# One tile in 64 of every other ring block gathered row by row from the SyncE queue

### Which function is being tuned?

```python
def rgcn_conv(x, src, dst, edge_type, W, root, bias):
    x_src = x[src]
    msg = jnp.zeros((src.shape[0], W.shape[2]), x.dtype)
    for r in range(NUM_RELATIONS):
        msg = msg + jnp.where((edge_type == r)[:, None], x_src @ W[r], jnp.zeros((), x.dtype))
    cnt = jnp.zeros((num_nodes, NUM_RELATIONS), x.dtype).at[dst, edge_type].add(1.0)
    norm = 1.0 / jnp.maximum(cnt[dst, edge_type], 1.0)
    agg = jax.ops.segment_sum(msg * norm[:, None], dst, num_segments=num_nodes)
    return agg + x @ root + bias
```

### Which lines change?

One tile of 64 (the last, number 63) of ring places 1, 3, 5, 7, 9 and 11 is no longer gathered by POOL; fetch gets 63 as its count there. SP issues 128 DMAs of one table row each for it, to one partition each, after it has read the row numbers into registers, four to a load. The row numbers come by one more DMA a tile, of one column of idx1_d into one partition (row_idx, two halves), issued at the start of the gather before. ACT waits in addition for rows_in. SP's queue is put in a new order: in every turn it goes through the ring places b = 0 to 12; at an odd one it gathers, and after that, in all turns but the last, it waits for the rows that POOL brought to place b-1 (11 and 12 at the last) and reloads that place's indices. Turn 0 now stands ahead of the wait for started and of the root or x1 load.

```diff
+BY_SP = tuple(range(1, RING, 2))
...
+        row_idx = s.sb("row_idx", [1, 2, P], I32)
...
+        rows_in = [s.sem(f"rows_in{b}") for b in range(RING)]
+        row_idx_in, rows_claimed = s.sem("row_idx_in"), s.sem("rows_claimed")
+        by_pool = [SPAN - 1 if b in BY_SP else SPAN for b in range(RING)]
+        table_rows = NODES1 * RELS
...
+            def load_row_idx(n, half):
+                at = bass.ds(n * SPAN + SPAN - 1, 1) if not isinstance(n, int) else slice(
+                    n * SPAN + SPAN - 1, (n + 1) * SPAN)
+                sp.dma_start(row_idx[:, half, :], env.idx1_d[:, at].rearrange("q a -> a q")).then_inc(row_idx_in, 16)
+
+            def gather_rows(i, j, b):
+                loaded = i * len(BY_SP) + j + 1
+                sp.wait_ge(row_idx_in, 16 * loaded)
+                sp.sem_inc(rows_claimed, 1)
+                if b + 2 < RING:
+                    load_row_idx(i * RING + b + 2, (j + 1) % 2)
+                sp.wait_ge(free, i * RING + b + 1)
+                sp.sem_inc(rows_claimed, 1)
+                for c in range(P // 4):
+                    _, where = nc.values_load_multi_w_load_instructions(
+                        row_idx[0:1, j % 2, 4 * c:4 * c + 4], engines=[sp.engine], min_val=0, max_val=table_rows - 1)
+                    for q, v in enumerate(where):
+                        p = 4 * c + q
+                        sp.dma_start(rows[p:p + 1, b * SPAN + SPAN - 1, :], table[bass.ds(v, 1), :]
+                                     ).then_inc(rows_in[b], 16)
+
+            def turn(i, reload):
+                load_row_idx(i * RING + BY_SP[0], 0)
+                for b in range(RING):
+                    if b in BY_SP:
+                        gather_rows(i, BY_SP.index(b), b)
+                    if reload:
+                        for d in ((b - 1,) if 0 < b < RING - 1 else (b - 1, b) if b else ()):
+                            sp.wait_ge(landed[d], (i + 1) * (16 * by_pool[d]))
+                            load_idx((i + 1) * RING + d, d)
...
+            turn(0, True)
             sp.wait_ge(started, 1)
...
-            with sp.Fori(0, TURNS - 1) as i:
-                for b in range(RING):
-                    sp.wait_ge(landed[b], (i + 1) * (16 * SPAN))
-                    sp.dma_start(idx[:, b, :], env.idx1_d[:, bass.ds((i + 1) * RTILES + b * SPAN, SPAN)]
-                                 ).then_inc(idx_in[b], 16)
+            with sp.Fori(1, TURNS - 1) as i:
+                turn(i, True)
+            turn(TURNS - 1, False)
...
-                    fetch(pool, rows[:, b * SPAN:(b + 1) * SPAN], table, idx[:, b], SPAN, landed[b])
+                    fetch(pool, rows[:, b * SPAN:(b + 1) * SPAN], table, idx[:, b], by_pool[b], landed[b])
...
-                    act.wait_ge(landed[b], (i + 1) * (16 * SPAN))
+                    act.wait_ge(landed[b], (i + 1) * (16 * by_pool[b]))
+                    if b in BY_SP:
+                        act.wait_ge(rows_in[b], (i + 1) * (16 * P))
```

More of the change, by code:

```diff
@@ L998, in _, with load_idx @@
         def _(sp):
+            def load_idx(n, b):
+                at = bass.ds(n * SPAN, SPAN) if not isinstance(n, int) else slice(n * SPAN, (n + 1) * SPAN)
+                sp.dma_start(idx[:, b, :], env.idx1_d[:, at]).then_inc(idx_in[b], 16)
+            def load_row_idx(n, half):
[26 more added lines that the diff above has]
+                            load_idx((i + 1) * RING + d, d)
             for b in range(RING):
-                sp.dma_start(idx[:, b, :], env.idx1_d[:, b * SPAN:(b + 1) * SPAN]).then_inc(idx_in[b], 16)
+                load_idx(b, b)
             if norm:
```

### What does the profiler show before the change?

One profiled execution on the slowest core, in us unless ns is written; L12 is line 12 of the kernel. 1 busy time (PEld: TensorE's weight loads), 2 busy tenths in 40 slices (PEclk: granted clock), 3 DMA queues, 4 the chain that ended last, 5 costly groups with the idle time before them and its releaser, 6 DMA issues. The chain is left out here.

```text
span 18894.8 us, 198531 instructions
## 1 busy us (share of the span) xinstructions
PE 7735.9 (41%) x33299; PEld 6930.8 (37%) x33300; DVE 3706.3 (20%) x4254; ACT 2904.5 (15%) x13762; POOL 13516.1 (72%) x14217
## 2 busy tenths in 40 slices
PE   5443155434434334334335333434434434334333
PEld 2332144433334334334334333433433334334333
DVE  3225711111111111111112111111111111111113
ACT  2000111111111111111111111111111111111111
POOL 3772777777777777777773777777777777777774
PEclk8556555555555555555556555555555555555555
DMA  3212100000000000000002100000000000000001
GB/s 103 53 53 92 13 7 7 7 7 7 7 7 7 7 7 7 7 7 7 7 7 62 11 7 7 7 7 7 7 7 7 7 7 7 7 7 7 7 7 10
DMA packets 659321, 296.35 MB, mean 16 GB/s; under 512 B 351575, under 2 KB 628332, under 8 KB 657922
## 3 DMA queue, kind: packets, MB, share of 16 engines
q0 software_dynamic: 455680, 168.10, 8.2%
q1 hardware_dynamic: 202813, 124.51, 2.6%
q10 hardware_dynamic: 406, 0.09, 0.0%
HBM read 207.97 MB, written 87.17 MB: 16 GB/s over the span
## 5 line engine op out<-in xcount | busy, mean ns | idle before, releaser
L110 POOL DMA_INDIRECT l_rows<-table,l_idx x13312 | 12644.5, 950 | 4621.5 <-issue 4056.3
L1058 PE MATMUL l_ps<-l_rows,l_hot 128*128 x28160 | 6320.2, 375 | 146.5 <-issue 0.2
L1058 PEld LDWEIGHTS l_ps<-l_rows,l_hot 128*128 128x128 f32 x28160 | 6139.5, 330 | 471.2 <-issue 471.2
L1038 ACT ACTIVATE l_rows<-l_rows,all_big 128x16 f32<-128x16 f32 x13312 | 2662.4, 292 | 13550.8 <-DMA l_rows<-table,l_idx 13550.5
L1055 PE MATMUL l_ps<-l_zero 1*128 1x128 bf16 x1760 | 457.4, 260 | 9452.3 <-issue 9452.3
L1055 PEld LDWEIGHTS l_ps<-l_zero 1*128 1x128 bf16 x1760 | 175.3, 100 | 9590.6 <-issue 9590.6
L1091 DVE TENSOR_TENSOR all_big<-all_big,l_ps 128x128 f32 x1760 | 506.2, 288 | 13782.8 <-PE l_ps L1058 13782.8
L1097 DVE TENSOR_TENSOR l_hot<-l_ps,all_local 128x1024 f32<-128x1024 f32 x1760 | 2125.5, 1218 | 50.4 <-issue 49.8
L110 POOL DMA_INDIRECT s_rows<-table,s_idx x832 | 785.0, 944 | 317.9 <-issue 253.0
L559 PE MATMUL s_ps<-s_rows,s_hot 128*128 x1792 | 411.1, 421 | 0.0
L559 PEld LDWEIGHTS s_ps<-s_rows,s_hot 128*128 128x128 f32 x1792 | 379.9, 321 | 82.5 <-issue 82.0
(11 more groups left out here) (183 smaller groups left out, 1562.8 us busy)
## 6 DMA issues: line engine op xcount, KB each, us to landing
l_rows<-table,l_idx POOLq DMA_INDIRECT x13312, 2.3
table<-midt_out SPq DMA_DIRECT2D x49, 512.0 KB
table<-x1t_out SPq DMA_DIRECT2D x48, 512.0 KB, 2.6
table<-ed_out SPq DMA_DIRECT2D x48, 320.0 KB
s_rows<-table,s_idx POOLq DMA_INDIRECT x832, 2.6
idx_d<-ed_typ SPq DMA_DIRECT2D x2, 3328.0 KB, 10.1
l_idx<-idx_d SPq DMA_DIRECT2D x208, 32.0 KB, 1.8
ed_typ<-in_edge_type_dram SPq DMA_DIRECT2D x2, 2912.0 KB
```

The costliest lines, as they stand in the source:

```text
L110: pool.indirect_dma_start(out=out[:, j, :], out_offset=None, in_=table, in_offset=bass.IndirectOffsetOnAxis(ap=idx[:, j:j + 1], axis=0)).t ...
L1038: last = nc.scalar.activation(at, at, ACT.Copy, scale=env.big0[:, bass.ds((i * RING + b) * SPAN + j, 1)])
L1058: last = nc.tensor.matmul(sums[g % 2][:, bass.ds((v % GROUP) * FEAT, FEAT)], hot[:, g % 2, j, :], rows[:, bass.ds(v // GROUP, 1), :].rearr ...
```

### What were the times without the change?

| | |
|---|---|
| median of 3 runs | 18901.5 us (18842.48 to 18905.12) |
| the profiled execution's own time | 18896.57 us |
| its span, first to last instruction | 18894.8 us |
| work around the span | 1.8 us |
| mean granted TensorE clock | 0.519 of full speed |

### What was expected?

POOL's gathers, 1.248 us each, bound the kernel; 94 fewer on the path save 117.3 us and SP's work is hidden: 18896.6 - 117.3 = 18779.3, plus 4.9 to the runs' median gives 18784 us, range 18720 to 18905.

### Did it help?

Run time went down by 0.51%.

The changed kernel takes **18788.4 us** (median of 4 runs, 18786.42 to 18792.05) against 18903.3 of the kernel before on the same chip (median of 4, 18842.48 to 18909.19). The ratio of the runs is 0.9949, 95% interval 0.9929 to 0.9968; the ratio of the medians is 0.9939. The forecast was 18784, 0.62% less. A second set of runs of the same kernel, on another occasion, gave 18816.7 (6 runs) against 18929.0 (9 runs): ratio 0.9949, 0.9931 to 0.9968, and 0.9941 by the medians.

The account below looks back on a forecast made before the run.

Parts of the forecast that it names:

- What bounds the kernel: In the layers, POOL's gathers set the pace at 1.248 us each; 94 fewer on the path save 117.3 us.
- The layer's end: It hangs on block 101 and four PE spans of 60.2 us following without a gap; the last two blocks have slack.
- 47 and not 48 a layer: POOL loses 48 gathers a layer; the one in block 102 buys nothing, leaving 47 on the path.
- The price of a row: On SP, register load, making usable, address, issue and gaps sum to 0.87 us a row, 111 us a tile.
- The cover: SP's 111 us a tile fits into 158.5 us of POOL's gathers, so the added work costs nothing.
- the break-even's place: SP's turn becomes longer than POOL's 1030 us at 1.33 us a row.
- What was moved: On SP, index reloads up to 111 us later and root and x1 loads behind turn 0 cost nothing.
- The release in layer one: PE's first release comes at 2807.6; POOL asks for it 7.5 us sooner than before, and 28.7 us remain.
- The stuck DMA: The 37.7 us stall behind the root load moves to the second turn's row numbers; 149 stays under 158.5 us.
- Rival 1: SP's one-partition DMAs each hold the queue until landed, 1.8 us: 5.8 ms added, 24.6 ms; 10 in 100.
- my own worry: Semaphore writes land only after every earlier write of that DMA engine, POOL's among them; no row showed its cost.
- Rival 2: SP's rows slow POOL's gathers; 8.9 ns each erases the gain, 20 ns for two thirds gives 18958; 9 in 100.

Follow-up runs that it names:

- the kernel with all 13 places: The changed kernel with SP gathering tile 63 of all 13 ring places and row numbers not bounds-checked: 18680.5 us, ratio 0.9882.
- the first four experiments: Changed kernel, SP's rows in turn 0 alone: 18763.5 us; kernel before, last two blocks left out: 18928.1; changed kernel, nine places on SP: 18758.6; ten: 19847.4.
- its first later profile: The kernel before, unchanged, profiled once more: 18875.95 us.

### Why was the prediction right?

**What bounds the kernel.** POOL's count of gathers times 1.248 us, right. In the layers 113.7 us were gained with the shorter gather and 117.7 with the longer, against 94 x 1.248 = 117.3. In the first pair 57.4 came off between layer one's first gather and its block 101, and 57.8 in layer two, where 47 x 1.248 = 58.7 was forecast for each; 1.3 were lost again between the layers. The layer's end hangs where the prediction put it. PE's first of the four last spans waits, and the fourth begins 180.7 us later with no wait of its own, 109.8 us sooner than in the earlier trace rows:

```profile
18427.38 0.26 PE L1096 MATMUL l_ps<-l_zero 1*128 1x128 bf16 x1 [24.53 <-issue]
...
18608.06 0.26 PE L1096 MATMUL l_ps<-l_zero 1*128 1x128 bf16 x1 [4.80 <-issue]
```

The whole profiled execution gained 18896.6 - 18786.8 = 109.8, since its layer one began 4.0 us later, ahead of everything the change touches.

**The time itself.** That the median came within 5 us of 18784 is partly luck. By their times all four runs of the first set lay near one pair of levels, the late start with the shorter gather, and so did three of the four of the kernel before. In the second set the changed kernel's median was 18816.7, 33 us above the forecast. The gain is the part that the sum explains.

**47 and not 48 a layer.** Shown by the run without the last two blocks. For this change it is worth 2.5 us, below what its own timing can tell; for a larger share of the last blocks it would decide.

**The price of a row.** 0.87 us was the sum and 0.83 the measurement, 111 us and 105.7 a train, but the terms were not as good as the sum. Four values into registers took 550 ns, not 963: PE's price for each further value did not carry over to SP. The issue took 225 ns, not 333, so the one-partition load of the earlier trace rows was the nearer row and the register address adds only its 42 + 29 ns. What made up for both were the gaps, 0.04 us between each two of the many small instructions (44 ns in the mean over 20 us of a train); I had counted 0.05 once a row. In the trace the check of one value, 152 + 18 ns, takes 0.26 us with them, and I had 0.18; taking the check out brought the train down by (105.6 - 72.5) / 128 = 0.26 us a row.

**The cover.** Right that it was free: 84 trains are worth 1.0 us. Right on the break-even's place: 1.33 us a row at six places is the same as 1030 / 108.5 = 9.5 places at 0.83, and nine gain where ten lose. Wrong in one sentence, that a SP turn which is too long holds POOL. It holds ACT and PE; POOL runs on into the ring's slack, for the eight turns of a layer at least.

**What was moved.** The index reloads behind the trains cost nothing, as POOL waited for indices only at the layers' starts. The release in layer one came at 2811.9 and POOL's second turn at 2840.8, 28.9 us apart; 28.7 was forecast. The stuck DMA moved to the row numbers of the second turn as forecast, with 38.8 us (its row stands below), and it came nearer to hurting than the 9.5 us of the forecast say: the train behind it ended at 3007.2, 3 us before POOL's last gather of that block began.

```profile
L1113 PEldq EVENT_SEMAPHORE  x4: 51/51/51, 2811.9 to 2992.5; - x4
...
L1060 POOLq FUSED_REGOPS  x1: 44/44/44, 2840.8 to 2840.8; - x1
...
L1012 SPq DMA_DIRECT2D l_row_idx<-idx_d x96: 507/570/38795, 1752.1 to 17974.7; - x96
```

**Rival 1** (completion of one-partition DMAs one behind another) did not occur. Rows went at 0.83 us and 0.57, and with two queues together at 0.57 on SP and 0.59 on ACT. A row takes longer than that to land. In the kernel with all 13 places, at 0.57 us a row, a late train ended at 2961.15, and ACT, which waited for it, began 1.1 us later, 1.3 us after the issue of the last row began:

```profile
2888.58 72.57 SPq L1028 DMA_DIRECT2D l_rows<-table  x128
...
2962.21 12.80 ACT L1080 ACTIVATE l_rows<-l_rows,all_big 128x16 f32<-128x16 f32 x64 [106.20 <-DMA l_rows<-table]
```

So two rows are under way at once, and they do not queue up behind each other over a train. The page's packet counts show what a row is. SP's queue of DMAs has 38400 packets more than before,

```profile
q1 hardware_dynamic: 202813, 124.51, 2.6%
```

in the kernel before, and in the changed one

```profile
q1 hardware_dynamic: 241213, 125.40, 2.8%
```

In the trace 12288 of them have 64 bytes, one for each row, and 26112 have 4 bytes, which is 12288 + 96 x 144: one for each row, and the rest for the 96 loads of row numbers. A row is thus one piece of data and is not spread over several DMA engines, as the prediction supposed; that all rows of a train use the same one is not seen in the profile.

The Trainium skill (DMA: Bandwidth & Descriptors, section Queues, rings and completion order) has a semaphore write land only after every earlier write of its DMA engine, across the queues. That POOL's and SP's rows could hold each other up by it was my own worry, and it costs nothing that these runs can show, at up to two rows in 0.59 us. The section that the prediction calls Anatomy of one DMA, in the same page of the Trainium skill, describes the path of GpSimd's DMAs and sets completion latency against setup; that SP's DMAs overlap is shown by the rows here and not by it.

**Rival 2** (slower gathers) did not occur either: 1.2483 us a gather with the trains, 1.2483 with seven eighths of them left out, 1.2485 with 19 trains a turn instead of 6, 1.2482 in the kernel before.

### What carries over to other kernels?

When one engine's instruction count is the bound, a small share of its work can go to a queue that is idle even at a much worse price: here 1.25 us of POOL's time was bought with 106 us of SP's, and it paid in full with six places and in all but 11 of 177 us with nine, as long as SP's turn fitted into POOL's. Work out the helper's break-even over the whole loop before choosing the share, since one unit beyond it turned 166 us of gain into 930 of loss; and first make the unit cheap, as dropping a check did here. Count as gain only what lies ahead of the last wait that sets the end: 256 gathers behind it were free.

### What did the runs show of the hardware that was not expected?

- **Two levels of POOL's gather.** Within one execution it is constant, and between executions it is 944 or 947 ns long (median; start to start 1.2482 or 1.2506 us in the kernel before), 34 us over 13312 gathers. Both kernels have both levels, and on one chip the profiles of the first four experiments have both. What sets it stays open.
- **Two levels ahead of layer one.** The first gather of layer one starts at 1676 to 1680 or at 1727 to 1736 us. The difference is there at the end of the first table already: the 196 f32 matmuls of stage_edges have a median of 822 ns in one and 587 in the other, and their weight loads 333 and 192, and the column of the granted clock says 1.00 in both. First the kernel before as first profiled, then its first later profile:

```profile
L329 PEld LDWEIGHTS ed_mul_ps<-ed_mix,ed_x_turned x196: 285/333/390, 22.7 to 240.2; 128*128 128x128 f32 x196
...
100.00:140.00 40.00, 30.07 (x45) 1.00 0.24 92
```

```profile
L329 PEld LDWEIGHTS ed_mul_ps<-ed_mix,ed_x_turned x196: 186/192/390, 22.9 to 176.0; 128*128 128x128 f32 x196
...
100.00:140.00 40.00, 30.18 (x80) 1.00 0.42 160
```

  In the same 40 us 80 matmuls fit where 45 did. The length of the weight loads tells which level the clock was at, since loads of this shape stand in the same trace at both levels, in mid-layer and in stage_middle:

```profile
L1058 PEld LDWEIGHTS l_ps<-l_rows,l_hot x1616: 286/333/338, 5003.6 to 5996.3; 128*128 128x128 f32 x180
5000.00:6000.00 1000.00, 352.37 (x1616) 0.50 0.08 7
...
L679 PEld LDWEIGHTS midt_mul_ps<-midt_mix,midt_x_turned x292: 186/190/337, 10251.9 to 10360.9; 128*128 128x128 f32 x146
10252.00:10361.00 109.00, 51.95 (x292) 0.99 0.78 224
```

  333 ns is their median at a granted clock of 0.50 (1.2 GHz) and 190 ns at 0.99 (2.4 GHz). With a late start TensorE therefore stayed at the lower level for all of the first table. With an early one it rose on the way: in the later profile the 34 loads up to 94 us have a median of 333 ns and the 162 from 95 us on 189. The 1.00 of the late start is no reading: the first entry of the clock in that trace stands at 325.4 us, and the column counts time without an entry as full speed. In the trace of the early start the first entry stands at 94.6 us and says 1.00. Why TensorE is granted the higher level at 95 us in some executions and not in others stays open.
- **A register load of several values is cheaper on SP than PE's price suggests**: 270 ns for one value, 550 for four; PE took 1921 for eight of 16 bits.
- **A one-row DMA costs its queue 225 ns on SP and 218 on ACT**, less than the 333 of a 128-partition load with a register address.
